# Two blocks joined into one, list scatters issued by rank, and seven pieces moved in the slot order

### What is the reference?

```python
# attention layer, x: (16, 512, 128), 16 heads of 8, FF = 512
out = layernorm(x, g1, b1) @ (sf_w * mask).T + sf_b
x1 = x + out
out = attention(layernorm(x1, g2, b2), ...)     # relu(scores) * causal, divided by its row sum
x2 = x1 + out
out = relu(layernorm(x2, g3, b3) @ ff1_w.T + ff1_b) @ ff2_w.T + ff2_b
x = layernorm(x + x2 + out)
# experts, xf: (8192, 128)
scores = softmax(xf @ wg.T)                     # 32 experts in 8 groups of 4
keep the 4 groups with the highest maxima, then idx, w = top 4 experts, w /= w.sum()
xe = each expert's tokens in order of the token, at most 1280
out = (silu(xe @ w1) * (xe @ w3)) @ w2 * weight
y = tokens' sums of out;  z = silu(xf @ sw1) * (xf @ sw3) @ sw2
return layernorm(x + y + z)
```

### What was edited?

Both stages now stand in one block, and the tiles of the experts lie in the memory of those sequence tiles that are done earlier; the router's tiles and ROWS keep memory of their own. The weights of the first four experts are loaded once the last attention products are done. The list scatters of a sequence go rank by rank, rank 3 first, and those of the last sequence count on four semaphores, one a rank, so that list 0 waits for rank 3 alone, list 1 also for rank 2, and so on. Seven pieces move by one to three slots (v; k_part2 with k_less2; ct; wo with xm, stats2 and aggr2; the last ff1 piece; t4 with x2T; exp), the block of norm2 goes ahead of q_rest and k_rest within a slot on DVE, and SP issues the copies to the score stacks ahead of the stores of x2 and xT. The six result tiles RES are the memory of XE, SH and HT.

```diff
-PE_AT = {..., "v": 0, ..., "ct": 27, "wo": 28, "t3": 35, "ff1": (36, 37, 38, 38), ..., "t4": 53, ...}
+PE_AT = {..., "v": 1, ..., "ct": 28, "wo": 29, "t3": 35, "ff1": (36, 37, 38, 39), ..., "t4": 52, ...}
-ACT_AT = {..., "k_part2": -5, ..., "ctT": 27, ..., "h1": (36, 37, 38, 38), "x2T": 53, "exp": 57}
+ACT_AT = {..., "k_part2": -6, ..., "ctT": 28, ..., "h1": (36, 37, 38, 39), "x2T": 52, "exp": 60}
-DVE_AT = {..., "v_out": 0, ..., "xm": 28, "stats2": 29, "aggr2": 30, "norm2": 33, ...}
+DVE_AT = {..., "v_out": 1, ..., "xm": 29, "stats2": 30, "aggr2": 31, "norm2": 33, ...}
-POOL_AT = {..., "k_less2": -4, "rstd2": 31, ...}
+POOL_AT = {..., "k_less2": -5, "rstd2": 31, ...}
...
+        last_sent = [sem(f"last_sent{i}") for i in range(TOPK)]
...
+        RES = [tile[:, :].rearrange("p (t d) -> p t d", t=TILES) for tile in (*XE, *SH, *HT)]
...
             def iteration(b):        # SP
                 c, e, nxt = b.shift(1), b.shift(-2), b.shift(2)
...
-                if e.live():
-                    sp.wait_ge(x2_ready, e.n + 1)
-                    ...              # stores of x2 and xT
                 if c.live():
                     ...              # copies to QS and KS
+                if e.live():
+                    sp.wait_ge(x2_ready, e.n + 1)
+                    ...              # stores of x2 and xT
...
+            sp.wait_ge(pv_done, 4 * NB)
+            def weights(e):
+                for dst, src in ((W1, w1), (W3, w3), (W2, w2)):
+                    sp.dma_start(dst[e % DEEP][:, :], src[e]).then_inc(list_in[e % DEEP], 16)
+            for e in range(DEEP):
+                weights(e)
             for i in range(2):
-                sp.wait_ge(rows_sent[i], SENT * NB // 2)
                 sp.wait_ge(x2_stored[i], 16 * NB // 2)
             sp.wait_ge(xT_saved, 16 * NB)
+            sp.wait_ge(rows_sent[0], SENT * (NB // 2))
+            sp.wait_ge(rows_sent[1], SENT * (NB // 2 - 1))
             for e in range(NE):
                 q = e % DEEP
                 after(sp, out_saved, (e - DEEP) * PER + 3)
+                if e < TOPK:
+                    sp.wait_ge(last_sent[TOPK - 1 - e], 16 * TILES)
                 sp.dma_start(LIST[q][:, :, :], slots_v[e]).then_inc(list_in[q], 16)
-                for dst, src in ((W1, w1), (W3, w3), (W2, w2)):
-                    sp.dma_start(dst[q][:, :], src[e]).then_inc(list_in[q], 16)
+                if e >= DEEP:
+                    weights(e)
...
             def scatter(f, at):      # POOL
-                tile, k = divmod(at, TOPK)
+                k, tile = TOPK - 1 - at // TILES, at % TILES
+                sent = last_sent[k] if f.n == NB - 1 else rows_sent[f.par]
...
-                ).then_inc(rows_sent[f.par], 16)
+                ).then_inc(sent, 16)
...
+            pe.wait_ge(pos_ready, NB)      # PE, ahead of the first transpose of the experts
+            pe.wait_ge(lg_ready, NB)
+            pe.wait_ge(x2T_ready, NB)
+            pe.wait_ge(xf_ready, NB)
+            pe.wait_ge(o_saved, 4 * NB)
             transpose(0)
```

More of the change, by code:

```diff
@@ L53 @@
 LN_EPS, SUM_EPS = 1e-5, 1e-9
[L58 to L61, removed]
+PE_AT = {"t1": -17, "sf": -15, "t2": -10, "q": -9, "k": -7, "v": 1, "pv": (5, 6, 7, 7), "by_token": 9, "ct": 28, "wo": 29, "t3": 35, "ff1": (36, 37, 38, 39), "ff2": (41, 42, 43, 44), "t4": 52, "logits": 54, "counts": 66}
+ACT_AT = {"n1T": -17, "n2T": -10, "q_out": -9, "k_out": -7, "q_part2": -8, "k_part2": -6, "save": 7, "ctT": 28, "n3T": 35, "h1": (36, 37, 38, 39), "x2T": 52, "exp": 60}
+DVE_AT = {"stats0": -22, "aggr0": -21, "norm0": -18, "x1": -15, "stats1": -14, "aggr1": -13, "norm1": -11, "q_rest": -9, "k_rest": -7, "v_out": 1, "den": 9, "rden": 10, "ctx": 11, "xm": 29, "stats2": 30, "aggr2": 31, "norm2": 33, "xf": 44, "stats3": 45, "aggr3": 46, "norm3": 49, "lg": 54, "group_max": 55, "group_top": 56, "group_four": 57, "group_mark": 58, "group_left": 59, "masked": 60, "top": 61, "top_four": 62, "top_mark": 63, "sel": 64, "weight_sum": 65, "row": 66, "pos": 66, "carry": 67, "slots8": 67, "idx": 68}
+POOL_AT = {"rstd0": -21, "xsf": -20, "rstd1": -12, "x1b": -8, "xfb": -8, "q_less2": -7, "k_less2": -5, "rstd2": 31, "xs": 31, "rstd3": 47, "row": 68, "scatter": (69, 70, 73, 74, 75, 75, 77, 77, 78, 78, 80, 81, 82, 83, 84, 85)}
 TAKEN_MARK = float(2 ** 22)
@@ L156, in build @@
         TICK, WARM = sb("TICK", [P, 1]), sb("WARM", [P, TILES])
+        ROWS = pair("ROWS", [P, TILES, ROW])
+        X2T = sb("X2T", [P, SEQ])
+        LG, ML = sb("LG", [P, TILES, NE]), sb("ML", [P, TILES, NE])
+        GM, GM8 = sb("GM", [P, TILES, GROUPS]), sb("GM8", [P, TILES, 8])
+        GR, KG = sb("GR", [P, TILES, GROUPS]), sb("KG", [P, TILES, GROUPS])
+        RMAX, NRMAX = sb("RMAX", [P, TILES]), sb("NRMAX", [P, TILES])
+        M8 = sb("M8", [P, TILES, 8])
+        MR = sb("MR", [P, TILES, NE])
+        SEL = sb("SEL", [P, TILES + 1, NE], BF16)
+        EXWM, ZW = sb("EXWM", [P, 2, TILES, NE]), sb("ZW", [P, 2, TILES])
+        EX, WM = EXWM[:, 0, :, :], EXWM[:, 1, :, :]
+        PB = sb("PB", [P, TILES, NE])
+        CARRY = sb("CARRY", [P, NE])
+        D8 = sb("D8", [P, TILES, 8])
+        IDX = pair("IDX", [P, TILES, TOPK], I32)
         seq_scope = ExitStack()
         place = seq_scope
+        ATT = pair("ATT", [P, 4, TILES * SEQ])
+        QS, KS = pair("QS", [P, NH2, SEQ], BF16), pair("KS", [P, NH2, SEQ], BF16)
         X, X1B, XFB = pair("X", [P, TILES, D]), pair("X1B", [P, TILES, D]), pair("XFB", [P, TILES, D])
@@ L272, in build, with ring @@
         SENT = 16 * TILES * TOPK
-        seq_block = seq_scope.enter_context(nc.Block())
-        @seq_block.sync
+        seq_scope.close()
+        place = ctx
+        DEEP, YDEEP = 4, 6
+        def ring(name, shape, dt=FP32, n=DEEP):
+            return [sb(f"{name}_{i}", shape, dt) for i in range(n)]
+        W1, W2, W3 = ring("W1", [P, D]), ring("W2", [P, D]), ring("W3", [P, D])
+        LIST, OUTB = ring("LIST", [P, CT, ROW]), ring("OUTB", [P, CT, D])
+        TAKEN, RANK, IDS = ring("TAKEN", [P, CT, NE], FP32, 2), ring("RANK", [P, CT], FP32, 2), ring("IDS", [P, CT], I32)
@@ new lines, in build @@
+        RSUM, WT = ring("RSUM", [P, CT], FP32, 2), ring("WT", [P, CT])
+        XE, SH, HT = pair("XE", [P, SEQ]), pair("SH", [P, SEQ]), pair("HT", [P, SEQ])
+        XSH, X2B = pair("XSH", [P, SEQ]), pair("X2B", [P, TILES, D])
+        ZX = sb("ZX", [P, NB, TILES, D])
+        YA, YB = sb("YA", [P, NB, TILES, D]), sb("YB", [P, NB, TILES, D])
+        RES = [tile[:, :].rearrange("p (t d) -> p t d", t=TILES) for tile in (*XE, *SH, *HT)]
+        SUMS = 8
+        FSTATS, FMV = ring("FSTATS", [P, TILES, 6], FP32, SUMS), ring("FMV", [P, TILES, 2], FP32, SUMS)
@@ new lines, in build @@
+        FVE, FRSTD, FSHIFT = (ring(n, [P, TILES], FP32, SUMS) for n in ("FVE", "FRSTD", "FSHIFT"))
+        list_in = [sem(f"list_in{i}") for i in range(DEEP)]
+        shared_in = [sem("shared_in0"), sem("shared_in1")]
+        scattered = [sem(f"scattered{i}") for i in range(DEEP)]
+        (tr_done, xe_ready, h_done, silu_done, ht_ready, ffn_done, out_saved, taken_ready, rank_ready, ids_ready) = (
+            sem(n) for n in ("tr_done", "xe_ready", "h_done", "silu_done", "ht_ready", "ffn_done", "out_saved",
+                             "taken_ready", "rank_ready", "ids_ready"))
@@ new lines, in build @@
+        rsum_ready, wt_ready = sem("rsum_ready"), sem("wt_ready")
+        ya_in, yb_in = [sem(f"ya_in{i}") for i in range(4)], [sem(f"yb_in{i}") for i in range(4)]
+        last_in = [sem(f"last_in{i}") for i in range(NB // 2)]
+        out_stored = [sem(f"out_stored{i}") for i in range(YDEEP)]
+        (plane_laid, zx_added, near_added, far_added, total_done, fstats_done, faggr_done, feps_added, frstd_ready,
+         shift_ready, res_ready) = (sem(n) for n in (
+            "plane_laid", "zx_added", "near_added", "far_added", "total_done", "fstats_done", "faggr_done",
+            "feps_added", "frstd_ready", "shift_ready", "res_ready"))
@@ new lines, in build @@
+        BY_PE, BY_DVE = range(4), range(4, 12)
+        SHARED = -1
+        CHUNKS = []
+        for e in range(NE):
+            CHUNKS += [(e, 0, 4), (e, 4, 4), (e, 8, 2), (SHARED, 2 * (e % 2), 2)]
+        PER = len(CHUNKS) // NE
+        NCH = len(CHUNKS)
+        OWN = [k for k, ch in enumerate(CHUNKS) if ch[0] != SHARED]
+        LISTED, SCATTERED = 16 * 4, 16 * CT
+        T_BANK, H1_BANK = [SC[:, 0, :], SC[:, 1, :]], [SC[:, 2, :], SC[:, 3, :]]
+        H3_BANK, OUT_BANK = [LA[:, :], LB[:, :]], [LC[:, :], O[:, :]]
@@ L277, in _ @@
+        SUM_BANK = [*T_BANK, *H1_BANK, *H3_BANK, *OUT_BANK]
+        block = ctx.enter_context(nc.Block())
+        @block.sync
         def _(sp):
@@ L316, in iteration @@
                                     ).then_inc(stack_in[c.par], 16)
-            run_sequences(iteration)
-        @seq_block.gpsimd
+                if e.live():
+                    sp.wait_ge(x2_ready, e.n + 1)
```

(210 more changed lines are left out.)

173 lines of the change are left out of this document (removed).

### What does the profiler show before the change?

One profiled execution on the slowest core, in us unless ns is written; L12 is line 12 of the kernel. 1 busy time (PEld: TensorE's weight loads), 2 busy tenths in 40 slices (PEclk: granted clock), 3 DMA queues, 4 the chain that ended last, 5 costly groups with the idle time before them and its releaser, 6 DMA issues. The chain is left out here.

```text
span 1260.7 us, 23505 instructions
## 1 busy us (share of the span) xinstructions
PE 1014.9 (81%) x7800; PEld 588.4 (47%) x7800; DVE 715.0 (57%) x2733; ACT 503.0 (40%) x820; POOL 787.7 (62%) x888
## 2 busy tenths in 40 slices
PE   2668888788888888888888750499988988898696
PEld 1324454354445444544454440366756665565342
DVE  5545776676677667777776541155534433443376
ACT  1345554544554455545555310133332322232007
POOL 3213336746866685668666567377777777777757
PEclk9989999999999999999999965699998998899799
DMA  2566757824543444245424121657564455443596
GB/s 74 162 175 186 216 155 205 211 88 128 149 136 92 130 146 125 85 138 151 133 74 145 60 75 65 189 167 210 159 200 134 135 175 170 141 135 102 185 343 228
DMA packets 220004, 188.43 MB, mean 149 GB/s; under 512 B 19952, under 2 KB 194160, under 8 KB 219888
## 3 DMA queue, kind: packets, MB, share of 16 engines
q1 hardware_dynamic: 120560, 101.11, 26.9%
q10 hardware_dynamic: 76800, 43.59, 12.4%
q0 software_dynamic: 22528, 42.24, 10.2%
HBM read 63.59 MB, written 98.11 MB: 128 GB/s over the span
## 5 line engine op out<-in xcount | busy, mean ns | idle before, releaser
L1114 POOL DMA_INDIRECT y<-OUTB,IDS x320 | 306.5, 958 | 116.4 <-issue 95.1
L369 POOL DMA_INDIRECT slots<-ROWS,IDX x256 | 252.9, 988 | 78.7 <-issue 78.7
L903 PE MATMUL O<-ATT,VONE 128*9 128x512 f32 (+3 forms) x2048 | 179.3, 446 | 19.3 <-ACT ATT L719 18.5
L494 DVE SCALAR_TENSOR_TENSOR ATT<-SC,CAUSAL 128x512 f32<-128x512 f32 x256 | 164.4, 684 | 52.6 <-PE SC L871 45.3
L716 ACT ACTIVATE ATT<-SC 128x1024 f32<-128x1024 f32 x128 | 131.1, 1024 | 130.6 <-PE SC L871 129.9
L871 PE MATMUL SC<-QS,KS 64*128 64x128 bf16 (+1 forms) x2048 | 128.7, 237 | 35.0 <-DMA KS<-KP 28.5
L350 POOL TENSOR_TENSOR VE<-MV,EPS 128x4 f32<-128x4 f32 x64 | 12.9, 202 | 226.8 <-DVE MV L471 226.5
L1151 ACT ACTIVATE SH<-SC 128x256 f32<-128x256 f32 (+1 forms) x128 | 62.8, 490 | 206.5 <-PE LA L1271 121.9
L871 PEld LDWEIGHTS SC<-QS,KS 64*128 64x128 bf16 x2048 | 59.1, 95 | 131.4 <-issue 62.5
L1279 PEld LDWEIGHTS LC<-W,HT 128*128 128x128 f32 x384 | 57.7, 211 | 70.1 <-DVE HT L1206 46.6
L1270 PE MATMUL SC<-XE,W 128*128 128x512 f32 (+1 forms) x192 | 89.1, 548 | 0.0
(11 more groups left out here) (214 smaller groups left out, 1891.3 us busy)
## 6 DMA issues: line engine op xcount, KB each, us to landing
LIST<-slots SPq DMA_DIRECT2D x32, 810.0 KB
slots<-FILL ACTq DMA_DIRECT2D x64, 324.0 KB, 4.2
y<-FILL ACTq DMA_DIRECT2D x32, 512.0 KB, 3.8
QS<-QP SPq DMA_DIRECT2D x96, 128.0 KB
KS<-KP SPq DMA_DIRECT2D x96, 128.0 KB
YA<-y SPq DMA_DIRECT2D x8, 1024.0 KB, 10.5
W<-in_w_dram SPq DMA_DIRECT2D x96, 64.0 KB
slots<-FILL ACTq DMA_DIRECT2D x32, 162.0 KB
```

The costliest lines, as they stand in the source:

```text
L369: pool.indirect_dma_start(out=slots[:, :], out_offset=bass.IndirectOffsetOnAxis(ap=IDX[f.par][:, tile, k:k + 1], axis=0), in_=ROWS[f.par][ ...
L494: last = nc.vector.scalar_tensor_tensor(out=att_diagonal(hg, side, h), in0=SC[:, 2 * (s % 2) + side, :].rearrange("p (k q) -> p k q", k=TI ...
L903: last = nc.tensor.matmul(O[32 * i:32 * i + DH + 1, key * P:SEQ], VONE[b.par][:, key, 4 * hg + i, :], att, start=key == 0, stop=key == 2)
L1114: pool.indirect_dma_start(out=y4[:, :], out_offset=bass.IndirectOffsetOnAxis(ap=IDS[q][:, tile:tile + 1], axis=0), in_=OUTB[q][:, tile, :] ...
```

### How fast was the old version?

| | us |
|---|---|
| median of 3 runs | 1265.23 |
| profiled execution, its own time | 1263.56 |
| its span in the profile | 1260.7 |
| PE busy | 1014.9 (81%) |
| POOL busy | 787.7 (62%) |
| DVE busy | 715.0 (57%) |
| ACT busy | 503.0 (40%) |
| granted TensorE clock, mean | 0.937 |

### Faster or slower?

Run time went down by 2.8%.

The changed kernel takes 1231.13 us (median of 4 runs, 1229.71 to 1232.71) against 1266.58 us for the kernel before (median of 4 runs, 1262.98 to 1268.51): a ratio of 0.9717, 95% interval 0.9693 to 0.9741. That is faster, and by more than the range on record allowed (1234 to 1255 us). The profiled execution took 1232.24 us, its span is 1230.5 us.

The account below looks back on a forecast made before the run. The prediction took POOL alone to set the pace from the experts to the end; an earlier first result scatter gave 16 to 17 us and the sequences 3 us, for 1245.5 us, between 1234 and 1255 us.

Parts of the forecast that it names:

- POOL sets the pace of the experts, so what brings the first result scatter forward moves the end by as much: Experts to final sums: POOL alone sets the pace, its 320 result scatters 306.5 us busy with 116.4 us idle before them.
- The list load can go 15.2 us earlier: Boundary: list 0 waits for four of the last sequence's 16 list scatters, so loads at about 784.2 us, not 799.42 us.
- Early weights save 1 to 2 us more: Boundary: the weights are there already instead of landing behind the list, an estimated 1 to 2 us more saved.
- The sequences gain 3 us: Sequences: stack copies first and earlier k_part2 touch only a 5.7 us wait; 3 us put on all, less certain.
- The slower way: VectorE's tighter order costs 1.5 us a sequence, 24 us: Sequences: aggr2 two slots ahead of norm2, not three; DVE, then PE lose 1.5 us each sequence, about 1272 us; slower 0.05.

### Why was the prediction right and wrong?

The direction was right, and the time, 1231.13 us, was below the forecast range of 1234 to 1255 us. The change gains in two places. One is the boundary between the sequences and the experts, from the last sequence's first list scatter to the first result scatter, where the rank order (the list scatters of one rank after those of another, the first expert's rank first) lets the first expert's list be loaded after four list scatters instead of sixteen (18.0 us in the profiles, 14 us by the timed ratios). The other is the sequences, where above all exp, the router's exponential on ScalarE, leaves a stretch in which ScalarE was full (12.2 us in the profiles, 22 us by the timed ratios, give or take 5). The forecast gave 16 to 17 us to the first and 3 us to the second. The second is the term that failed.

*POOL sets the pace of the experts, so what brings the first result scatter forward moves the end by as much.* Right: the first result scatter came 30.2 us earlier, the span is 30.2 us shorter, and from there to the end both take 445.2 us.

*The list load can go 15.2 us earlier.* Right. With the rank order alone undone and the blocks still joined the load went 21.4 us after the last sequence's first list scatter instead of 6.2 us, the boundary was 36.7 us instead of 21.2 us, and the kernel's ratio to the one before went from 0.9717 to 0.9830.

*Early weights save 1 to 2 us more.* The sum held, but not its reason. With the rank order undone, the blocks joined and the weights early, the boundary was 2.5 us shorter than before. Of these 1.7 us lie between the last awaited scatter and the load, which goes 2.4 us after the scatter's start instead of 4.1 us, and only 0.5 us between the load and PE's start. In the changed kernel PE starts as late as 5.9 us after the load, with the last of the first four experts' weights issued 20.9 us ahead of the load, against 5.5 us before with the weights behind the list. The list comes in there while the other list scatters are still being issued; that this is what holds it up was not tried. The changed kernel's boundary is 18.0 us shorter and not 16.4 us because PE then took 9.0 us to the first result and not 10.6 us: its granted clock was at half of full speed for 2.9 us of that stretch and not for 6.1 us. The forecast had no such term; without it its 16 to 17 us would have been met.

*The sequences gain 3 us.* This is the step that failed. The forecast went through the waits of the stack copies and the later ct, wo and xm, put 3 us on all of it as a guess, and never priced exp and the last feed-forward piece (the last quarter of ff1 and h1), which were in the diff too. ScalarE was busy for 40% of the span, and its share hid that in the last three slots of a sequence it had no gap at all: three feed-forward pieces, exp, a copy and two score groups one behind the other, 5 us. With the slot order of before and only exp moved to slot 60 the pitch of the sequences (start to start, the median of nine) fell from 42.14 to 41.28 us and the ratio to the kernel before from 0.9889 to 0.9765. With only exp put back in the changed kernel the pitch rose from 41.21 to 42.13 us and the ratio from 0.9717 to 0.9791. Exp is 0.95 us of work, and 0.86 us of pitch went with it in each steady sequence, of the 0.91 us that the whole change took off. The last feed-forward piece adds less: with it and two small pieces of the keys put back beside exp, the pitch was 42.64 us, 0.51 us more than with exp alone put back. The full stretch stood in the profile before, in the rows of ScalarE of one steady sequence in order of time; that it set the pitch is shown by the runs with exp moved.

*The slower way: VectorE's tighter order costs 1.5 us a sequence, 24 us.* VectorE's moves (v, ct, wo and xm with its statistics one slot later, norm2 ahead of q_rest and k_rest) do cost, and by way of VectorE and then PE, but 0.21 us a sequence and not 1.5. With VectorE's moves undone the pitch fell from 41.21 to 41.00 us and the kernel took 1219.23 us beside 1260.88 us for the kernel before, ratio 0.9671 (0.9643 to 0.9700, so not clear of the changed kernel's 0.9693 to 0.9741). The tight distance from aggr2 to norm2 shows as a small wait: norm2 waited for the value between them in each of the 16 sequences, 6.9 us in all, and without these moves once, 1.6 us. The moves did a second thing that the forecast did not have: they put norm2 beside three adds of POOL, where its four pieces take 3.90 us instead of 1.39 us. PE's weight loads wait for norm2 1.8 us in each sequence with these moves (14.3 us in eight). Which share of the 0.21 us is the wait's and which the stretch's was not tried.

What stays open: how much of the timed gain of the order lies in the first six sequences. Their part varies from profile to profile even between kernels of the same slot order (below), and the ratios come from different comparisons, so the 12.2 us of the two profiles and the 22 us of the ratios can't be brought to one figure. The fifteen pitches of 16 sequences at 0.91 us each would be 13.7 us, an estimate that takes the first six to gain like the others.

### What carries over to other kernels?

Where every engine repeats a fixed order of work, read one steady round of each engine's rows in time order, and look for a stretch with no gap ahead of what another engine waits for; an engine that is busy 40% of the time can set the pitch there, and a piece that nobody needs soon belongs in its idle stretch. Price every line of the diff, also those that look like side issues. At a stage boundary, order the producer's writes by who reads them first, and let the first reader wait for its own part: here waiting for four scatters in place of sixteen let the first load go 15.2 us earlier.

### What did the runs show of the hardware that was not expected?

VectorE's norm2, four pieces that write 128x128 f32 each, took 3.90 us while POOL added 128x512 f32 tiles three times (445.33 to 449.29 us), and, with VectorE's moves undone, 1.39 us where a single operation of POOL overlapped its start. Over the whole run one piece took 1200 ns in the median (973 ns in the mean) against 335 ns (437 ns) with VectorE's moves undone. The Trainium skill, page "SBUF — State Buffer", section "Who interferes with whom", says that VectorE's tensor_scalar in its two-port mode and GpSimd shut each other out for whole instructions, the one that issues first keeping the other waiting. The trace agrees in that POOL's first add starts ahead of norm2 (445.33 and 445.47 us) and the four pieces end with POOL's third add (449.37 and 449.29 us); no run here shows in which mode norm2 ran.

TensorE's clock made 1.6 us of the boundary, an estimate from the times at either level. From PE's start on the first expert's list to the first result PE worked without a gap in both kernels, 10.57 us in the kernel before and 9.00 us in the changed one; the granted clock was 0.50 (the 1.2 GHz level) for the first 6.10 and 2.94 us and 1.00 (2.4 GHz) for the rest. PE had idled for 42.2 and 25.8 us ahead of it. Why the clock rose sooner in the one was not tried.

The start of a run, when the lists are filled, is uneven. The changed kernel and the one with the list scatters by tile have the same slot order, yet the seventh sequence begins at 295.6 us in the one profile and at 287.8 us in the other. Four runs of the changed kernel lie within 3.0 us of each other, so how far the 7.8 us come from the kernel and how far from the execution is not shown. The stretch from 41 to 300 us in both, changed kernel first (us, then busy us of PE, PEld, DVE, ACT, POOL, the granted TensorE clock, the DMA engines' share, GB/s):

```profile
41.00:300.00 259.00, 217.10 (x2150) 107.98 (x2149) 176.19 (x637) 130.05 (x182) 112.72 (x127) 0.93 0.71 174
```

The one with the scatters by tile:

```profile
41.00:300.00 259.00, 219.26 (x2222) 111.56 (x2221) 181.04 (x658) 133.24 (x186) 116.88 (x131) 0.97 0.64 177
```

The granted clock, a mean over the stretch, is lower in the first, 0.93 against 0.97 of full speed, and the DMA engines are busier (0.71 against 0.64) for about the same GB/s. Which of the two led was not tried. It makes one profile a poor measure of that stretch, and the pitch after it a good one.
